# Router layers one and two: from single float32 products to three products of rounded operands and their rests

## What was changed

Every product of layers 1 and 2 becomes three: rounded weights by rounded input, the rest of the weights by rounded input, rounded weights by the rest of the input. All operands are float32r.

- Pool, within the branch and behind its key copies, waits for both weight loads (the new semaphore `s_rwl`) and writes, for each of five 128 x 512 pieces, a rounded copy and then the rest by a subtraction. PE waits for all five (`s_rws`) before the first product.
- ACT writes the transposed normed x rounded (`xn_hi`, one half at a time) and the relu rows of layer 1 rounded (`h1_hi`). It executes as many instructions as before. Behind the branch its copy of `xn_hi` now stands ahead of the last row of layer 2.
- DVE gets new work: for each half one subtraction for the rest of x (`low_xn`), and for each of the four rows of layer 1 (`low_rows`) the bias and relu again from PSUM in float32 (`h1_f`) and a subtraction of `h1_hi`.
- PE: `hidden_products` has a part HI (weights' two parts by the rounded input, 2 instructions in layer 1, 8 in layer 2) and a part LO (rounded weights by the rest, 1 and 4). HI of layer 2 waits for DVE to have read the bank; LO waits for all four rests.

```diff
-        HIDDEN_AT = {0: [(1, 0)], 1: [(1, 1), (1, 2)], 2: [(1, 3)], 4: [(2, 0)], 6: [(2, 1)], 8: [(2, 2)]}
+        HI, LO = 0, 1
+        HIDDEN_AT = {0: [(1, 0, HI)], 1: [(1, 0, LO), (1, 1, HI), (1, 1, LO), (1, 2, HI), (1, 2, LO)],
+                     2: [(1, 3, HI), (1, 3, LO)], 4: [(2, 0, HI), (2, 0, LO)], 6: [(2, 1, HI), (2, 1, LO)],
+                     8: [(2, 2, HI), (2, 2, LO)]}
+        SECOND_HALF = ((0, HI), (1, HI), (0, LO), (1, LO), (2, HI), (2, LO), (3, HI), (3, LO))
...
+                pool.wait_ge(s_rwl, 16 * 2)
+                for k in range(KH + 1):
+                    raw, hi, lo = ((rw1_sb[:], rw1_hi, rw1_lo) if k == 0 else
+                                   (rw2_sb[:, k - 1, :], rw2_hi[:, (k - 1) * HID:k * HID], rw2_lo[:, (k - 1) * HID:k * HID]))
+                    pool.tensor_copy(hi, raw).then_inc(s_rwh, 1)
+                    pool.wait_ge(s_rwh, k + 1)
+                    pool.tensor_tensor(lo, raw, hi.bitcast(F32), ALU.subtract).then_inc(s_rws, 1)
+                pool.wait_ge(s_rws, KH + 1)
...
             by_count(act, attention_act)
+            act.wait_ge(s_xT, NL + 2)
+            act.copy(xn_hi[:], bank(5)).then_inc(s_xTs, 1)
             hidden_rows(2, 0, 3)
-            act.wait_ge(s_xT, NL + 2)
-            act.copy(xnT[:, HALF:], bank(5)).then_inc(s_xTs, 1)
...
+            def low_xn(half):
+                dve.wait_ge(s_xTs, NL + half + 1)
+                dve.tensor_tensor(xn_lo[:], bank(4 + half), xn_hi[:], ALU.subtract).then_inc(s_xl, 1)
+
+            def low_rows(half, k):
+                m = KH * half + k
+                dve.wait_ge(s_h1s, m + 1)
+                if m >= 2:
+                    dve.wait_ge(s_h1l, m - 1)
+                c = C_B + E * KH + k
+                dve.tensor_scalar(h1_f[:, m % 2, :], bank(m % 4), consts[:, c:c + 1], 0.0, ALU.add, ALU.max
+                                  ).then_inc(s_h1f, 1)
+                dve.wait_ge(s_h1f, m + 1)
+                dve.tensor_tensor(h1_lo[:, k, :], h1_f[:, m % 2, :], h1_hi[:, k, :].bitcast(F32), ALU.subtract
+                                  ).then_inc(s_h1l, 1)
...
+                        if period == NQ + 1 and s == 0:
+                            low_xn(0)
+                        if period == NQ + 1:
+                            for layer, k in rows_at(s - 1):
+                                if layer == 1:
+                                    low_rows(0, k)
...
             normalise(x1, range(4, NT), NL + 2)
+            low_xn(1)
+            for k in range(KH):
+                low_rows(1, k)
...
+                if layer == 1:
+                    w = slice(k * P, (k + 1) * P)
+                    if part == HI:
+                        if half:
+                            pe.wait_ge(s_h2s, n - 3)
+                        pe.matmul(o, rw1_hi[:, w], xn_hi[:], start=True, stop=False)
+                        pe.matmul(o, rw1_lo[:, w], xn_hi[:], start=False, stop=False)
+                    else:
+                        pe.wait_ge(s_xl, half + 1)
+                        pe.matmul(o, rw1_hi[:, w], xn_lo[:], start=False, stop=True).then_inc(s_h1, 1)
...
+                if part == HI:
+                    pe.wait_ge(s_h1s, KH * (half + 1))
+                    pe.wait_ge(s_h1f, n + 1)
+                    for c in range(KH):
+                        w = slice(c * HID + k * P, c * HID + (k + 1) * P)
+                        pe.matmul(o, rw2_hi[:, w], h1_hi[:, c, :], start=(c == 0), stop=False)
+                        pe.matmul(o, rw2_lo[:, w], h1_hi[:, c, :], start=False, stop=False)
+                else:
+                    pe.wait_ge(s_h1l, KH * (half + 1))
+                    for c in range(KH):
+                        w = slice(c * HID + k * P, c * HID + (k + 1) * P)
+                        last = pe.matmul(o, rw2_hi[:, w], h1_lo[:, c, :], start=False, stop=(c == KH - 1))
+                    last.then_inc(s_h2, 1)
...
             by_count(pe, attention_pe)
-            hidden_products(2, 0, 3)
+            hidden_products(2, 0, 3, HI)
             turn_xn(1)
+            hidden_products(2, 0, 3, LO)
             pe.wait_ge(s_xTs, NL + 2)
-            for k in range(KH):
-                hidden_products(1, 1, k)
+            for k, part in SECOND_HALF:
+                hidden_products(1, 1, k, part)
...
             router_chunks(0)
-            hidden_products(2, 1, 0)
-            router_logits(0)
-            for k in range(1, KH):
-                hidden_products(2, 1, k)
+            for step, (k, part) in enumerate(SECOND_HALF):
+                hidden_products(2, 1, k, part)
+                if step == 2:
+                    router_logits(0)
```

More of the change, by code:

```diff
@@ L93, in program @@
         xn = sb("xn", [P, NT, D])
-        xnT = sb("xnT", [P, TOK])
+        with ExitStack() as queries:
+            xnT = queries.enter_context(nc.sbuf_tensor("xnT", [P, TOK], F32))
+        xn_hi = sb("xn_hi", [P, HALF], F32R)
+        xn_lo = sb("xn_lo", [P, HALF], F32R)
         x1 = sb("x1", [P, NT, D])
@@ L103, in program @@
         rw1_sb = sb("rw1_sb", [P, HID])
-        rw2_sb = sb("rw2_sb", [P, KH, HID])
+        with ExitStack() as loaded:
+            rw2_sb = loaded.enter_context(nc.sbuf_tensor("rw2_sb", [P, KH, HID], F32))
+        rw2_lo = sb("rw2_lo", [P, KH * HID], F32R)
         rw3_sb = sb("rw3_sb", [P, KH, RS])
@@ L206, in program @@
         rise = kv_flat[:, 16 * W:16 * W + 4 * HALF].rearrange("p (b k) -> p b k", b=4)
+        rw1_hi, rw1_lo = q_hi[:, 0:HID], q_lo[:, 0:HID]
+        rw2_hi = shared[:, 13 * HALF:13 * HALF + KH * HID]
+        h1_f = id_row[:].rearrange("p (b l) -> p b l", b=2)
         rden = sba("rden", [P, H])
@@ L219, in program @@
         with ExitStack() as hidden:
-            h1 = hidden.enter_context(nc.sbuf_tensor("h1", [P, KH, TOK], F32))
+            h1_hi = hidden.enter_context(nc.sbuf_tensor("h1_hi", [P, KH, HALF], F32R))
+            h1_lo = hidden.enter_context(nc.sbuf_tensor("h1_lo", [P, KH, HALF], F32R))
             h2 = hidden.enter_context(nc.sbuf_tensor("h2", [P, KH, TOK], F32))
@@ L386, in jobs_at, with rows_at @@
             return range(0 if step < 0 else upto(step - 1), upto(step))
-        HIDDEN_AT = {0: [(1, 0)], 1: [(1, 1), (1, 2)], 2: [(1, 3)], 4: [(2, 0)], 6: [(2, 1)], 8: [(2, 2)]}
+        HI, LO = 0, 1
[3 more added lines that the diff above has]
+        SECOND_HALF = ((0, HI), (1, HI), (0, LO), (1, LO), (2, HI), (2, LO), (3, HI), (3, LO))
+        def rows_at(s):
+            return [(layer, k) for layer, k, part in HIDDEN_AT.get(s, ()) if part == LO]
         def by_count(eng, emit):
@@ L728, in hidden_rows @@
             def hidden_rows(layer, half, k):
-                src, done, to, c = ((s_h1, s_h1s, h1, C_B + E * KH) if layer == 1 else
-                                    (s_h2, s_h2s, h2, C_B + E * KH + KH))
+                src, done, to, c = ((s_h1, s_h1s, h1_hi[:, k, :], C_B + E * KH) if layer == 1 else
+                                    (s_h2, s_h2s, h2[:, k, half * HALF:(half + 1) * HALF], C_B + E * KH + KH))
                 n = KH * half + k
                 act.wait_ge(src, n + 1)
-                act.activation(to[:, k, half * HALF:(half + 1) * HALF], bank(n % 4), ACT.Relu,
-                               bias=consts[:, c + k:c + k + 1]).then_inc(done, 1)
+                act.activation(to, bank(n % 4), ACT.Relu, bias=consts[:, c + k:c + k + 1]).then_inc(done, 1)
             def attention_act(T):
@@ L789, in attention_act @@
                     for s in range(steps):
-                        if period == NQ + 1 and s - 1 in HIDDEN_AT and s != 3:
-                            for layer, k in HIDDEN_AT[s - 1]:
+                        if period == NQ + 1 and s != 3:
+                            for layer, k in rows_at(s - 1):
                                 hidden_rows(layer, 0, k)
@@ L814, in attention_act @@
                             act.wait_ge(s_xT, NL + 1)
-                            act.copy(xnT[:, 0:HALF], bank(4)).then_inc(s_xTs, 1)
+                            act.copy(xn_hi[:], bank(4)).then_inc(s_xTs, 1)
                         if period == NQ + 1 and s == 3:
-                            for layer, k in HIDDEN_AT[s - 1]:
+                            for layer, k in rows_at(s - 1):
                                 hidden_rows(layer, 0, k)
             by_count(act, attention_act)
+            act.wait_ge(s_xT, NL + 2)
+            act.copy(xn_hi[:], bank(5)).then_inc(s_xTs, 1)
             hidden_rows(2, 0, 3)
-            act.wait_ge(s_xT, NL + 2)
-            act.copy(xnT[:, HALF:], bank(5)).then_inc(s_xTs, 1)
             for k in range(KH):
@@ L1407, in _, with hidden_products @@
             keep_clock(3, 10, all_b)
-            def hidden_products(layer, half, k):
+            def hidden_products(layer, half, k, part):
                 n = KH * half + k
-                cols = slice(half * HALF, (half + 1) * HALF)
+                o = bank(n % 4)
                 if layer == 1:
```

(17 more changed lines are left out.)

9 lines of the change are left out of this document (6 added, 3 removed).

## The computation

```python
x = x + jnp.tanh(g_xattn[0]) * xattn(_layernorm(x), ctx_1024, Wq, Wkv, Wc)   # argmax over 6404 memory rows, then attention
x = x + jnp.tanh(g_ffn[0]) * ffn(_layernorm(x), ...)
# ffn: x is (1024, 128), rW1 (128, 512), rW2 (512, 512), rW3 (512, 8)
h = jax.nn.relu(x @ rW1 + rb1)
h = jax.nn.relu(h @ rW2 + rb2)
scales = jax.nn.softmax(h @ rW3 + rb3, axis=-1)
topk_scales, topk_experts = jax.lax.top_k(scales, 2)
# each token goes to its 2 of 8 experts (capacity 160), through eW1 (128 to 512), relu, eW2 (512 to 128), weighted sum
```

## Where the time went without the edit

| | |
|---|---|
| median of 3 runs | 332.01 us (330.14 to 335.82) |
| the profiled execution | 334.08 us, span 332.3 us |
| mean granted PE clock | 0.983 |
| PE busy | 289.4 us, 87% of the span |
| DVE busy | 189.9 us, 57% |
| ACT busy | 155.8 us, 47% |
| Pool busy | 79.0 us, 24% |

### Profiler output for the unedited kernel

One profiled execution on the slowest core, in us unless ns is written; L12 is line 12 of the kernel. 1 busy time (PEld: TensorE's weight loads), 2 busy tenths in 40 slices (PEclk: granted clock), 3 DMA queues, 4 the chain that ended last, 5 costly groups with the idle time before them and its releaser, 6 DMA issues.

```text
span 332.3 us, 5318 instructions
## 1 busy us (share of the span) xinstructions
PE 289.4 (87%) x1781; PEld 213.9 (64%) x1781; DVE 189.9 (57%) x686; ACT 155.8 (47%) x333; POOL 79.0 (24%) x165
## 2 busy tenths in 40 slices
PE   5899999999898669779998988998889987778993
PEld 2688999999784236456776765664333433368993
DVE  4585566776898866987778787020120207625344
ACT  1665555554442036666676764885214110045630
POOL 3874136544656231000000001000032000334000
PEclk9999999999999998999999998999999999979999
DMA  7732565665110000065540000100001000011002
GB/s 235 245 122 78 186 204 195 212 202 168 60 32 9 8 25 3 1 213 205 134 125 0 6 3 4 35 0 2 0 7 33 0 0 3 15 32 21 13 2 63
DMA packets 18460, 24.09 MB, mean 72 GB/s; under 512 B 2121, under 2 KB 14987, under 8 KB 18427
## 3 DMA queue, kind: packets, MB, share of 16 engines
q1 hardware_dynamic: 16836, 20.39, 18.4%
q0 software_dynamic: 1184, 3.14, 4.0%
q10 hardware_dynamic: 406, 0.16, 0.2%
HBM read 12.62 MB, written 10.93 MB: 71 GB/s over the span
## 4 chain that ended last, share of the span: by engine, by line
PE 60%; DVE 19%; issue 6%; DMA 6%; ACT 4%; POOL 3%; SPq 0%; DVEq 0%; ACTq 0%; POOLq 0%
PE ps L1421 8%; PE ps L1476 7%; PE ps L1530 6%; PE ps L1369 5%; PE ps L1370 4%; PE ps L1371 4%; DVE mx L1097 4%; PE ps L1508 4%; PE ps L1648 3%; PE ps L1654 3%; PE ps L1677 2%; PE ps L1416 2%; DMA kv_nat<-in_ctx_dram 2%; DVE kv_nat L1088 2%; DVE kv_nat L939 2%
## 5 line engine op out<-in xcount | busy, mean ns | idle before, releaser
L1369 PE MATMUL ps<-shared,q_hi 128*128 128x400 f32 (+1 forms) x128 | 46.4, 363 | 1.5 <-DVE best L939 0.7
L699 ACT ACTIVATE gain<-ps 128x400 f32<-128x400 f32 (+1 forms) x64 | 32.4, 506 | 30.9 <-PE ps L1371 29.7
L1097 DVE TENSOR_REDUCE mx<-ps 128x1 f32<-128x384 f32 x84 | 40.9, 547 | 9.6 <-PE ps L1508 9.5
L939 DVE CUSTOM_DVE_ANT_0 kv_nat<-ps,gain 128x400 f32<-128x400 f32 (+1 forms) x64 | 36.0, 571 | 17.4 <-PE ps L1371 14.3
L1370 PE MATMUL ps<-shared,q_hi 128*128 128x400 f32 (+1 forms) x128 | 44.2, 346 | 0.0
L1371 PE MATMUL ps<-shared,q_lo 128*128 128x400 f32 (+1 forms) x128 | 44.1, 345 | 0.0
L805 ACT ACTIVATE kv_nat<-ps 128x512 f32<-128x512 f32 x72 | 39.4, 601 | 9.3 <-PE ps L1530 8.7
L1530 PE MATMUL ps<-q_rows,k_blk 128*128 128x256 f32 x192 | 40.3, 302 | 2.5 <-DVE mx L1088 1.7
L1530 PEld LDWEIGHTS ps<-q_rows,k_blk 128*128 128x128 f32 x192 | 31.8, 193 | 8.3 <-issue 3.5
L1508 PE MATMUL ps<-k_blk,q_rows 128*128 128x384 f32 x84 | 28.5, 365 | 1.5 <-DVE mx L1097 1.4
L611 POOL TENSOR_TENSOR rstd<-var_eps,minus_half 128x4 f32<-128x4 f32 x2 | 2.1, 1034 | 115.6 <-DVE var_eps L1128 115.6
(11 more groups left out here) (297 smaller groups left out, 508.8 us busy)
## 6 DMA issues: line engine op xcount, KB each, us to landing
m_rows<-kv_nat SPq DMA_DIRECT2D x48, 201.0 KB, 1.9
kv_nat<-in_ctx_dram SPq DMA_DIRECT2D x5, 640.0 KB, 9.7
ew_sb<-in_L_ffn_eW_dram SPq DMA_DIRECT2D x1, 2048.0 KB, 10.7
rw_sb<-in_L_ffn_rW_dram SPq DMA_DIRECT2D x1, 1024.0 KB, 5.4
x_sb<-in_x_dram SPq DMA_DIRECT2D x2, 256.0 KB, 3.6
xn_rows<-xn SPq DMA_DIRECT2D x2, 256.0 KB, 2.3
out_dram<-fin SPq DMA_DIRECT2D x4, 128.0 KB, 1.8
rw_sb<-in_L_ffn_rW_dram SPq DMA_DIRECT2D x1, 256.0 KB, 2.9
```

What stands on the lines that cost most here:

```text
L699: act.activation(gain[:, m % 3, 0:end - start], ps[:, b:b + end - start], ACT.Relu).then_inc(s_rl, 1)
L939: dve.tensor_tensor_reduce(out=m_all[b2][:, start:end], in0=ps[:, b:b + end - start], in1=gain[:, m % 3, 0:end - start], scale=1.0, scalar ...
L1097: dve.tensor_reduce(to, sc, AX.X, ALU.max).then_inc(s_p1u, 1)
L1369: pe.matmul(o, q_h, hi, start=True, stop=False)
```

## A guess before measuring

PE was taken to bound the kernel, with DVE taking over within layer 1. Of 7.7 us PE saving, 2.6 are lost to DVE's rests and the branch: 332.0 - 5.1 = 326.9 us, range 323.8 to 330.5.

## Measured

Change in run time: -1.5%.

The changed kernel takes 328.31 us against 333.74, medians of 20 runs each. The ratio is 0.9854, 95% interval 0.9828 to 0.9879; it leaves out, on both sides, the runs that lie over 1.5% above the fastest of their kernel. That is 4.9 us (the plain medians lie 5.4 apart), clear of noise and under the 2% that was called a change. The forecast was 5.1 us less, 326.9 from a median of 332.0. Its level is 1.4 us too low because the 20 runs of the kernel before have a median 1.7 us above the three that it started from.

The account below looks back on a forecast made before the run.

Parts of the forecast that it names:

- the projection: End of half 0 in the router stage: tile 7's projection (L1562) at about 243.5 us, against 243.89 before.
- the logits: Router stage, half 1: `router_logits(0)` starts at 259.7 us instead of 260.77, when the LO part ends.
- the replay: Router stage: each engine's instruction list stepped through with the new prices from trace moments; last ACT row 5.1 us earlier.
- the 2.6 us lost: Router stage: the part of PE's 7.7 us saving lost to DVE's rests and the branch.
- PE's saving: Layers 1 and 2: three float32r products cost 0.675 us against 0.868 for one float32 product; 40 products save 7.7 us.
- DVE's price: Layer-1 rests: bias-and-relu 757 ns, subtraction 698 ns, 1.45 us a row, 5.8 us for four rows.
- DVE's rests hold PE in half 0: Layer 2, half 0: PE finishes its HI part at 235.35 us and waits for DVE's rests until 237.15.
- PE stays the bound: Rival for the router stage: the rests are hidden, all 7.7 us arrive, 324.3 us; chance 0.18.
- The residual sum of tile 6: DVE, half 0: queued behind the rests, moves from 234.0 to 237.15 us, just covered before PE's tile 7 transposes at 238.05.
- The code behind the branch: Branch end: code arrives late, as in the trace; PE resumes at 247.4 us, DVE's norm starts at 247.9.
- Half 1: Router stage: layer 1 starts at 250.9 us, DVE's rests end at 258.7, PE's LO part at 259.7; 1.1 us won.
- The clock fall: Rival in the router stage: PE gaps bring 4 us at half rate, costing up to 2 us, 328.9 us; chance 0.16.

Follow-up runs that it names:

- experiment 1: Changed kernel with DVE making each layer-1 row's rest by one subtraction from PSUM, without bias and relu; first ACT copy to last ACT row 36.70 us against 38.76.
- experiment 3: Changed kernel without layer 2's LO part and DVE's rests of rows; first ACT copy to last ACT row 31.14 us, ratio 0.9569 to the kernel before.
- experiment 4: Changed kernel without layer 2's product of the weights' rest, two float32 identity products filling PE's half-1 wait; first ACT copy to last ACT row 35.53 us.
- Experiment 9: Changed kernel with PE, ACT and DVE leaving the branch one step earlier; first ACT copy to last ACT row 37.71 us against 38.76; whole time 328.86 us.
- experiment 6: Changed kernel with Pool splitting five more 128x512 weight pieces; first ACT copy to last ACT row 38.56 us against 38.76; ratio 0.9836 to the kernel before.
- 11: Changed kernel with ACT making two unrounded rows and engines leaving the branch a step earlier, second run; 326.37 us, ratio 0.981 to the kernel before.

## Looking back

### Why the prediction was right, point by point

The sum came out because its landmarks did (the LO part, the projection, the exit, the logits, the last ACT row), each within 0.35 us, and not only their total. The 5.1 us come from the replay, which starts from moments in the trace; the 7.7 us saved do not enter it, and neither do the 2.6 us lost, which are the rest.

**PE's saving was too large.** A float32r product was priced at 0.225 us from a pair; it costs 0.23 (the chain above), 0.2325 over the eight of a HI part. Three cost 0.70 instead of 0.675. The float32 price of 0.868 was a little high as well, because the 10.42 us hold the latency of the last product: in the kernel before, ACT's last two rows start 3.44 us apart (268.73 and 272.17) for four products, 0.86 each; in the changed one they are 2.79 apart (264.54 and 267.33) for twelve. So 40 x (0.86 - 0.6975) = 6.5 us are saved, not 7.7, and 1.7 of them are lost, not 2.6. As for the float32r price, has a pair where the first gap is 0.23 and only the second, before a product of 400 columns, 0.22, and the mean of the two was taken. The other price of the prediction, a quarter of the float32 one, 0.217, is further off. It cost the forecast only about 0.3 us, because where PE waits for DVE or for the exit its price does not show; it shows in the last 28 products, which took 6.5 us instead of 6.3.

**DVE's price was right.** 757 and 698 ns were worked out, 746 and 692 measured. A row of rests starts every 1.39 us (four from 231.43 to 236.99), against 1.45. The semaphore (0.04) and the overlap (0.08) were as stated; the prediction's own terms add up to 1.415, and it took more. In a sentence of its own: the Trainium skill ("VectorE: DVE Perf Modes", the section on the TRN2 errata) gives (N + 151) / 0.96 ns for an addition of two float32 tensors, 691 at 512 columns, and the 692 measured for the subtraction agree.

**DVE's rests hold PE in half 0: right, and shown.** PE idles 1.35 us for them (1.8 forecast, the HI part being dearer) and goes on at 237.13 (237.15 forecast), experiment 1 shortens the stage by 2.06 us with PE's work unchanged, and experiment 3 is 4.4 us shorter than experiment 4, which has as many products of layer 2. The rival "PE stays the bound" falls.

**The residual sum of tile 6 was covered**, as said: it starts at 236.99 and PE's transposes for tile 7 at 238.15, behind the LO part. The projection of tile 7 came at 243.55 (243.5 forecast, 243.89 before).

**The code behind the branch came when it was said to**: PE at 247.58 (247.4), the norm at 247.92 (247.9). Experiment 9 shows the cause: the gaps go when the exit is moved. What in the exit takes the time, the arrival of code or something else, no run shows. One reading was wrong: DVE did not have "nothing to wait for" after its last instruction. The norm needs Pool's power, which in the kernel before ran until 246.61:

```profile
245.59 1.02 POOL L611 TENSOR_TENSOR rstd<-var_eps,minus_half 128x4 f32<-128x4 f32 x1 [41.70 <-DVE var_eps L1128]
```

So 1.75 of the 2.85 us belong to the exit. The forecast did not suffer, as it took the whole gap from the trace.

**Half 1**: layer 1 started at 250.89 (250.9), the logits of half 0 at 259.73 (259.7), the last ACT row at 267.33 (267.0). Here the DVE wait was smaller than forecast: PE's two HI parts end at about 258.6 and the rests at 258.64, because the higher price of a product and the quicker rests meet. The two errors offset, which is luck.

**Pool** took 9.7 us from 149.30 to 158.98 (149 to 159 forecast) and cost nothing (experiment 6).

**The clock fall** had a chance of 0.16 inside the stage, and its 328.9 is near the measured 328.31. It is still not what happened: in none of the three profiles with this work of PE (the changed kernel twice, experiment 6) does the clock fall between the first copy and the last ACT row, and the level is explained by the median of the kernel before. Behind the last row it does fall: in the changed kernel's profile PE waits there for ACT and DVE, and the granted clock is 0.67 from 270 to 271 us and 0.50 from 271 to 273. The logits of half 1 take 1.33 us of PE time there, in the kernel before 1.03. Such falls come in every profile, at different places. Two stretches of the kernel before and two of the changed one:

```profile
282.00:284.00 2.00, 0.87 (x6) 0.54 (x6) 1.97 (x13) 0.00 (x0) 0.00 (x0) 1.00 0.00 0
294.00:296.00 2.00, 1.86 (x21) 1.57 (x21) 0.53 (x3) 0.88 (x3) 0.92 (x1) 0.50 0.11 27
...
282.00:284.00 2.00, 2.00 (x6) 0.64 (x5) 1.53 (x7) 0.00 (x0) 1.11 (x1) 0.50 0.00 0
294.00:296.00 2.00, 2.00 (x17) 1.97 (x15) 0.15 (x1) 1.40 (x4) 0.37 (x1) 1.00 0.13 33
```

In eleven of the fourteen profiles the clock falls between 270 and 288 us, and the time from the last ACT row to the end of the span is 59.1 to 59.4 us. In the other three, the kernel before and experiments 9 and 11, it stays up until 288 us and falls between 288 and 298, and that time is 60.1 to 60.4. So the 0.8 us by which the span shrank more than the stage go with the place of the fall. What decides the place was not tested, and with one profile of the kernel before it is open whether the change moves it or chance does.

### What to carry to other kernels

When a product is replaced by several cheaper ones, count the operands' preparation by the engine that makes them, at the place where the products wait for it: here 6.5 us of PE work gave 4.8 us, and moving two of the eight bias-and-relu steps to the idle ACT gave 1.6 us back. An engine's "issue" gap behind a branch is hidden by leaving the branch before the engine has to wait for someone else, not after; first subtract what it would have waited for anyway, here 1.1 of 2.74 us. And work that makes PE's load thinner can cost its clock: two useless products in a gap of 1.8 us were worth 1.6 us in the stage.

### What the runs showed of the hardware

A float32 product of 128 x 128 by 128 x 512 cost 0.86 us and a float32r one 0.2325, a factor of 3.7. The float32r one is slower than a bf16 one of the same size: ten of those (L1330) start at 275.50 in the kernel before and take 2.32 us, 0.216 apart; the float32 product costs four of those. Both load new weights for each product; why they differ no run shows. PE's clock fell to half after a wait of 1.78 us between short bursts (busy 1.18 and 1.03 of 2 us, or 0.68 of 2 us), and did so in both runs at the same place, and not when the wait was filled; waits of 2.27 and 1.88 us earlier in the same profile, and the 1.35 us wait in half 0 of the changed kernel, left it at 1.00. In the eleven profiles in which DVE leaves the branch ahead of the norm, the norm came 1.6 to 1.8 us after Pool's power was done (2.69 to 2.87 us after DVE's last instruction); in the three in which DVE leaves it earlier, at once.
